# Two transfer batches a pair with buffers of their own, and another order in the first pair

**Profiler page.** One profiled execution on the slowest core, in us unless ns is written; L12 is line 12 of the kernel. 1 busy time (PEld: TensorE's weight loads), 2 busy tenths in 40 slices (PEclk: granted clock), 3 DMA queues, 4 the chain that ended last, 5 costly groups with the idle time before them and its releaser, 6 DMA issues.

```text
span 459.1 us, 7462 instructions
## 1 busy us (share of the span) xinstructions
PE 428.7 (93%) x2412; PEld 323.4 (70%) x2412; DVE 327.2 (71%) x609; ACT 228.9 (50%) x478; POOL 206.3 (45%) x177
## 2 busy tenths in 40 slices
PE   7899999994999799799899998999997999999997
PEld 6688887474766577476676675776765787788885
DVE  4998996366287867767668579677684851879886
ACT  4420104673275767856776677678763533053000
POOL 2120015555165758657667587586762004422000
PEclk9889999997599999999999999999998999999999
DMA  7915002000014667667777777777676986200010
GB/s 256 434 52 164 1 12 105 1 1 0 0 39 112 161 143 163 149 151 167 167 167 167 168 167 167 167 167 167 164 167 158 264 212 142 65 2 0 24 44 25
DMA packets 24592, 56.06 MB, mean 122 GB/s; under 512 B 7536, under 2 KB 10104, under 8 KB 24184
## 3 DMA queue, kind: packets, MB, share of 16 engines
q1 hardware_dynamic: 24568, 55.76, 47.2%
HBM read 13.79 MB, written 1.05 MB: 32 GB/s over the span
## 4 chain that ended last, share of the span: by engine, by line
PE 67%; SPq 13%; DVE 9%; ACT 6%; issue 3%; DMA 2%; ACTq 0%; DVEq 0%
SPq L393 13%; PE C L1101 11%; PE S L814 6%; PE S L816 6%; PE S L815 6%; PE S L1167 6%; PE S L1070 4%; PE S L1063 3%; PE S L1071 3%; PE S L1072 3%; ACT room L704 2%; PE S L912 2%; PE C L975 2%; PE S L937 1%; PE M L1019 1%
## 5 line engine op out<-in xcount | busy, mean ns | idle before, releaser
L704 ACT ACTIVATE room<-S,negmax 128x256 f32<-128x256 f32 (+7 forms) x128 | 94.3, 739 | 91.9 <-DVE negmax L1459 63.8
L1459 DVE TENSOR_REDUCE negmax<-S 128x1 f32<-128x640 f32 (+3 forms) x64 | 64.8, 1013 | 56.5 <-PE S L1075 56.4
L1449 DVE STREAM_TRANSPOSE room<-room 128x768 f32<-128x768 f32 (+4 forms) x96 | 92.4, 964 | 0.0
L1101 PE MATMUL C<-room,values 128*64 128x256 f32 (+3 forms) x608 | 69.0, 379 | 5.5 <-DMA room<-room 5.5
L1290 DVE SCALAR_TENSOR_TENSOR x<-S,wts,x 128x256 f32<-128x256 f32 x128 | 61.9, 484 | 8.5 <-PE S L816 4.6
L487 POOL TENSOR_TENSOR turned<-qT,cos_room 64x512 f32<-64x512 f32 x30 | 38.3, 1278 | 54.4 <-ACT swapped L661 53.8
L1101 PEld LDWEIGHTS C<-room,values 128*64 128x64 f32 x608 | 41.6, 140 | 29.9 <-issue 11.9
L814 PE MATMUL S<-whi,xhi 128*128 128x512 f32 x128 | 52.6, 411 | 0.2 <-DVE x L1290 0.2
L816 PE MATMUL S<-whi,xlo 128*128 128x512 f32 x128 | 51.8, 405 | 0.0
L815 PE MATMUL S<-wlo,xhi 128*128 128x512 f32 x128 | 51.7, 404 | 0.0
L1070 PE MATMUL S<-k_hi,q_hi 128*128 128x512 f32 (+3 forms) x128 | 48.2, 376 | 0.1
(11 more groups left out here) (195 smaller groups left out, 769.8 us busy)
## 6 DMA issues: line engine op xcount, KB each, us to landing
room<-room SPq DMA_DIRECT2D x384, 104.0 KB, 2.2
wq_room<-in_expert_w SPq DMA_DIRECT2D x8, 512.0 KB, 6.1
room<-in_W_qc SPq DMA_DIRECT2D x1, 2048.0 KB, 12.4
room<-in_W_o SPq DMA_DIRECT2D x1, 2048.0 KB, 17.6
x<-in_x SPq DMA_DIRECT2D x4, 256.0 KB, 3.5
wq_room<-in_W_qr SPq DMA_DIRECT2D x1, 1024.0 KB, 5.8
ctxT<-in_W_idx SPq DMA_DIRECT2D x1, 1024.0 KB, 4.8
out<-x SPq DMA_DIRECT2D x3, 256.0 KB, 2.1
```

What stands on the lines that cost most here:

```text
L704: act.activation(slots(stage[j])[:, :, h, at:at + w, :].rearrange("p a k n -> p k a n"), S[u % 3][:, from_col:from_col + w * P].rearrange( ...
L1101: mm = pe.matmul(cols[64 * h:64 * h + 64, t0:t0 + (count - 1) * out_step + 1:out_step, :], values[:, kt, :], blocks.rearrange("p a t n -> ...
L1449: dve.transpose(out=blocks, in_=blocks).then_inc(staged, 1)
L1459: dve.tensor_reduce(negmax[:, u % 3, h:h + 1], S[u % 3][:, 0:w], AX.X, ALU.max, negate=True).then_inc(negmax_ready, 1)
```

**Timings so far.**

| | before |
|---|---|
| time, median of three runs | 457.64 us (456.46 to 459.71) |
| profiled execution, its own time | 460.86 us |
| span of the profile | 459.1 us |
| TensorE busy | 428.7 us (93%) |
| VectorE busy | 327.2 us (71%) |
| ScalarE busy | 228.9 us (50%) |
| GpSimd busy | 206.3 us (45%) |
| granted TensorE clock, mean | 0.97 |
| share of the DMA engines taken by the hardware queue | 47.2% |
| chain that ended last | PE 67%, SPq 13%, DVE 9%, ACT 6%, issue 3%, DMA 2% |

**Reference program.**

```python
q_r, k_r = rope(cp @ W_qr), rope(x @ W_kr)
scores = einsum('bhqd,bhkd->bhqk', cat(q_c, q_r), cat(k_c, k_r)) * scale   # causal mask
probs = softmax(scores)
attn = einsum('bhqk,bhkd->bhqd', probs, v)
# sparse branch: top 8 rows of each of 8 gates, a small attention over them, its mean
sel = take_along_axis(x @ W_idx, top_k(x @ W_gate, 8))
io = mean(softmax(sel@W_sq @ (sel@W_sk).T / sqrt(ID)) @ (sel@W_sv) @ W_iout)
out = (attn + io) @ W_o
```

**Patch.** The batches of a pair become two: tiles 0, 1, 2, 3 and 7, and tiles 4, 5 and 6, each with a stage buffer and a target buffer of its own, of 18 blocks a head in place of 13. The units run 0 to 3, 7, 4, 5, 6. The transposes follow a table, the last two of a pair together in the next pair's first unit. The weighted sums go in three stretches, of at most two tiles a matmul. For the first pair, VectorE rotates the first half of both heads and GpSimd the second half, the low part of the keys is made ahead of the rotations, and all index steps move two units back. To make room, several small tiles lie over others, rotations work in place, and one tile is zeroed again near the end.

```diff
-GROUPS = ((0, 1, 2, 3), (4, 7), (5, 6))
-UNIT = [(qt, (0, 1)) for qt in GROUPS[0]] + [(qt, (h,)) for pair in GROUPS[1:] for qt in pair for h in range(2)]
+BATCH_TILES = ((0, 1, 2, 3, 7), (4, 5, 6))
+STRETCHES = ((0, (0, 1, 2, 3)), (0, (7,)), (1, (4, 5, 6)))
+UNIT = [(qt, (0, 1)) for qt in range(GT)] + [(qt, (h,)) for qt in (7, 4, 5, 6) for h in range(2)]
 UNITS = len(UNIT)
-BATCH = [0] * 4 + [1] * 4 + [2] * 4
-BATCHES = len(GROUPS)
+BATCHES = len(BATCH_TILES)
+BATCH = [[qt in tiles for tiles in BATCH_TILES].index(True) for qt, _ in UNIT]
+BATCH_AT = [BATCH.index(j) for j in range(BATCHES)]
+BATCH_END = [at + BATCH.count(j) for j, at in enumerate(BATCH_AT)]
 EXPS = 2 * NT
-BLOCKS = 13
-STEP = (3, 5, 6)
+BLOCKS = 18
 SLOT = 2 * BLOCKS * 32
 ROOM = 4 * SLOT
-TURN_LAG = 2
+TURN_AT = {0: (UNITS - 2, UNITS - 1), 2: (0,), 3: (1,), 4: (2,), 5: (3,), 6: (4, 5), 8: (6,), 9: (7,), 10: (8,), 11: (9,)}
...
 def place(j, qt):
-    return STEP[j] * qt if j == 0 else STEP[j] * GROUPS[j].index(qt)
-
-
-INDEX_AT = {"selected": 0, "sqkv": 1, "sscores": 2, "smean": 4, "sout": 5, "io": 6, "io_row": 7, "io_all": 8}
+    tiles = BATCH_TILES[j]
+    return sum(t + 1 for t in tiles[:tiles.index(qt)])
+
+
+INDEX_AT = {"selected": 2, "sqkv": 3, "sscores": 4, "smean": 6, "sout": 7, "io": 8, "io_row": 9, "io_all": 10}
...
         probs_base = base()
-        room = sb("room", [P, (BATCHES + 2) * ROOM])
+        room = sb("room", [P, 2 * BATCHES * ROOM])
         stage = [room[:, j * ROOM:(j + 1) * ROOM] for j in range(BATCHES)]
-        pT = [room[:, (BATCHES + i) * ROOM:(BATCHES + i + 1) * ROOM] for i in range(2)]
+        pT = [room[:, (BATCHES + j) * ROOM:(BATCHES + j + 1) * ROOM] for j in range(BATCHES)]
...
         q_hi = sb_over("q_hi", [P, 2, BANK], whi_base + 2 * T * 4)
         q_lo = sb_over("q_lo", [P, 2, BANK], whi_base + 3 * T * 4)
-        e_hi = sb("e_hi", [P, 2, P], F32R)
-        e_lo = sb("e_lo", [P, 2, P], F32R)
+        e_hi = sb_over("e_hi", [P, 2, P], wkv_base)
+        e_lo = sb_over("e_lo", [P, 2, P], wstack_base)
...
-        rwide = sb("rwide", [P, GT, 2, 64])
+        rwide = sb_over("rwide", [P, GT, 2, 64], wcp_base, F32)
         rT = sb("rT", [P, 2, BANK])
         ident = sb("ident", [P, P])
         identb = sb("identb", [P, P], BF16)
         causal = sb("causal", [P, P], BF16)
-        ones = sb("ones", [P, P])
+        ones = sb_over("ones", [P, P], hot_base, F32)
...
-
-                src, dst = stage[j], pT[(parity + j) % 2]
+            def spread_keys(j):
+
+                src, dst = stage[j], pT[j]
                 for turn in range(4):
                     for b in range(4):
                         s = (b + turn) % 4
                         sp.dma_start(dst[32 * s:32 * s + 32, b * SLOT:(b + 1) * SLOT],
                                      src[32 * b:32 * b + 32, s * SLOT:(s + 1) * SLOT]).then_inc(landed[j], 16)
-            def body(g, parity):
+            def body(g):
                 first = isinstance(g, int) and g == 0
-                for j in range(BATCHES):
-                    sp.wait_ge(staged, UNITS * g + 4 * (j + 1))
-                    if j == 0 and not first:
-                        sp.wait_ge(middle_done, g)
-                    if j == 1:
-                        sp.wait_ge(c_full, cr.n if first else c_group(g - 1, 1) + 1)
-                    if j == 2:
-                        sp.wait_ge(c_full, c_group(g, 0) + 1)
-                    spread_keys(g, parity, j)
+                sp.wait_ge(staged, UNITS * g + BATCH_END[0])
+                if not first:
+                    sp.wait_ge(outer_done, g)
+                spread_keys(0)
+                sp.wait_ge(staged, UNITS * g + BATCH_END[1])
+                sp.wait_ge(c_full, cr.n if first else c_group(g - 1, 1) + 1)
+                spread_keys(1)
             for g in range(PAIRS - 1):
-                body(g, g % 2)
+                body(g)
             sp.wait_ge(wslo_ready, PAIRS)
             for c in range(CHUNKS):
                 sp.dma_start(wraw[:, c, :, :], a["expert_w"][:, c, :, :]).then_inc(wexp_again[c], 16)
-            body(PAIRS - 1, 1)
+            body(PAIRS - 1)
             out_v = out.rearrange("(t p) n -> p t n", p=P)
             for i in range(4):
                 use = c_use(("bias", 1, i))
...
                 parts = swapped_parts[KV:P, :]
-                pool.tensor_tensor(turned, dst, cosT[:, cols], ALU.mult).then_inc(pool_step, 1)
+                pool.tensor_tensor(dst, dst, cosT[:, cols], ALU.mult).then_inc(pool_step, 1)
                 pool.tensor_tensor(parts, parts, sinT[:, cols], ALU.mult).then_inc(pool_step, 1)
                 pool.wait_ge(pool_step, step_base + 2 + 2 * n)
-                pool.tensor_tensor(dst, turned, parts, ALU.add).then_inc(roped, 1)
+                pool.tensor_tensor(dst, dst, parts, ALU.add).then_inc(roped, 1)
                 pool.wait_ge(roped, n + 1)
...
-                use = yr.use(("own", 0, half))
+            def own_rotate(h):
+
+                use = yr.use(("own", h, 1))
                 pool.wait_ge(use[2], use[3] + 1)
-                rotate(qT[KV:P, 0, BANK * half:BANK * (half + 1)], half, 2 + half, own_parts[0] if half else swapped[:, 0, :])
+                rotate(qT[KV:P, h, BANK:T], 1, 2 + h, own_parts[h])
             def edge_low(pair):
                 pool.wait_ge(ehi_ready, pair + 1)
...
             edge_low(0)
+            own_rotate(1)
             def body(g):
                 last = isinstance(g, int) and g == PAIRS - 1
...
             spread(2 * PAIRS - 1, 1)
+            pool.wait_ge(scores_ready, UNITS * (PAIRS - 1) + MERGED)
+            pool.memset(wstack[:, :, :].bitcast(U32), 0).then_inc(stack_zero, 1)
+            pool.wait_ge(landed[1], 256 * PAIRS)
             for c in range(CHUNKS):
-                if c % 2 == 0:
-                    pool.wait_ge(landed[1 + c // 2], 256 * PAIRS)
                 low_weights(pool, 1, c, wexp_again)
             for i in range(4):
                 low_activations(1, i)
...
                 for m in range(2):
+                    if (m, half) == (1, 1):
+                        act.wait_ge(roped, 2)
+                        act.copy(k_hi[:, :], keysT[:, :]).then_inc(khi_ready, 1)
                     bank, full, free, prior = yr.use(("latent_q", m, half))
...
-                    act.copy(k_hi[:, :], keysT[:, :]).then_inc(khi_ready, 1)
-            drain(t_use(("values",)), values[:, :, :], lambda b: b[:, :].rearrange("p (t n) -> p t n", t=NT),
-                  scale=1.0 / SCALE)
+                    drain(t_use(("values",)), values[:, :, :], lambda b: b[:, :].rearrange("p (t n) -> p t n", t=NT),
+                          scale=1.0 / SCALE)
             def edge_high(pair, n):
-                act.wait_ge(roped, n)
                 if isinstance(pair, int) and pair == 0:
-                    act.wait_ge(own_roped, 1)
+                    act.wait_ge(own_roped, 2)
+                else:
+                    act.wait_ge(roped, n)
                 act.copy(e_hi[:, :, :], qT[:, :, BANK - P:BANK]).then_inc(ehi_ready, 1)
-            edge_high(0, 3)
+            edge_high(0, None)
             def exponential(u, h):
                 qt, heads = UNIT[u]
...
                     act.wait_ge(negmax_ready, UNITS * g + u + 1)
-                    if u % 4 == 0 and not first:
+                    if u in BATCH_AT and not first:
...
                         h = HIGH_AT[u]
                         if first:
-                            act.wait_ge([roped, own_roped][h], [4, 2][h])
+                            act.wait_ge(roped, 3 + h)
...
-            def weigh(g, parity, j):
-
+            def weigh(g, s):
+
+                j, tiles = STRETCHES[s]
                 pe.wait_ge(landed[j], 256 * (g + 1))
-                if j < 2:
-                    pe.wait_ge(c_free, c_group(g, j))
-                tiles = GROUPS[j]
+                if s < 2:
+                    pe.wait_ge(c_free, c_group(g, s))
                 cols = C[:, :].rearrange("p (t n) -> p t n", t=GT)
                 for kt in range(max(tiles) + 1):
-                    qts = [qt for qt in tiles if qt >= kt]
-                    first_at, count = place(j, qts[0]) + kt, len(qts)
-                    step = STEP[j] if count > 1 else 1
-                    out_step = (qts[1] - qts[0]) if count > 1 else 1
-                    t0 = qts[0] % GT
-                    for h in range(2):
-                        blocks = slots(pT[(parity + j) % 2])[:, :, h, first_at:first_at + (count - 1) * step + 1:step, :]
-                        mm = pe.matmul(cols[64 * h:64 * h + 64, t0:t0 + (count - 1) * out_step + 1:out_step, :],
-                                       values[:, kt, :], blocks.rearrange("p a t n -> p t a n"),
-                                       start=(kt == 0), stop=(kt == max(tiles)))
-                mm.then_inc(middle_done if j == 1 else c_full, 1)
-
+                    for pair in (tiles[0:2], tiles[2:4]):
```

(138 more changed lines are left out.)

**Outcome.** The edit saved 0.86% of the run time.

| | before | after |
|---|---|---|
| time, median of 11 runs | 458.34 us (456.46 to 460.58) | 454.7 us (452.44 to 456.7) |
| ratio, 95% interval | | 0.9914 (0.9892 to 0.9936) |
| profiled execution, its own time | 460.86 us | 456.7 us |
| span of the profile | 459.1 us | 455.0 us |
| TensorE busy | 428.7 us (93%) | 426.0 us (94%) |

The account below looks back on a forecast made before the run. The prediction took the issuing of copies to pace each pair from the second on, with TensorE close behind and taking over after the change. 457.6 - 8 + 1.5 - 4 = 447 us, range 440 to 454.

Parts of the forecast that it names:

- 8 us back from the copy queue: Pairs from the second on: issuing 32 copies a pair instead of 48 takes the queue off the path, saving 8 us.
- 1.5 us lost to more matmuls: Weighted sums: the same columns cut into more matmuls cost 0.2 us a pair, 1.5 us in all.
- 4 us back in the first pair: First pair: index step two units later and first-half rotations done first let score tiles fill TensorE's hole, saving 4 us.
- two things press at once: From the second pair on: issuing 48 copies takes 30.7 us of a 30.8 us pair and paces it, TensorE close behind.
- The half microsecond: Five pairs outside the first and last stretches: each was to get back half a microsecond once the copy queue was relieved.
- 2.5 us in the third pair and 3 us at the end: Stretches where the copy queue had fallen behind: about 2.5 us back in the first, 3 us in the last.
- The strongest rival: ScalarE's seventh unit waits 2 us in seven pairs for the staged buffer, first pair gains nothing: about 465 us; slower, 0.06.
- a hole of 5.18 us: First pair: TensorE stood 5.18 us for index rows that VectorE copied only behind all its rotations.

**Why the prediction was wrong.**

The forecast was 447 us, from the kernel's 457.6 us by three terms: 8 us back from the copy queue, 1.5 us lost to more matmuls, 4 us back in the first pair. It came out at 454.7 us.

**Main cause of the outcome.** The gain comes from the first pair, and the batches give more than half of it back. With the first pair's part alone the kernel took 448.2 us against 459.0 us, 10.8 us less; the whole change takes 454.7 us, 6.5 us more than that part. The loss is in the steady pairs, which take 32.1 us in the new order of units and 30.7 us in the old, since TensorE stands longer for ScalarE to empty its bank. By the two profiled executions pairs two to seven are 7.5 us longer with the batches than without them (193.7 for 186.2 us), and the second pair starts 1.3 us later; the stretch behind the seventh pair is 3.0 us shorter. So the batches, forecast to gain 6.5 us (8 less 1.5), cost about as much. That the kernel became faster at all, as forecast, is luck: the first pair gave 10.8 us in place of 4 us and covered the loss.

**The step that failed: "two things press at once", so that TensorE takes over at a shorter pair once the queue is relieved.** 48 issues of 0.64 us make 30.7 us, and a pair took 30.8 us; I took the agreement for a cause. With half of the copies left out of the kernel before, a pair still took 30.7 us. TensorE was busy 29.4 us of it and waited 1.2 us for ScalarE, and that already was the whole pair. The half microsecond I had counted back in each of five pairs did not exist. The queue did cost something, in stalls: with half of the copies the kernel took 452.2 us, 6.8 us less than before. The forecast's 2.5 us in the third pair and 3 us at the end were of this kind, and the changed kernel has 2.7 us of them from the eighth pair on. Its third pair is 1.3 us shorter than before (32.15 us for 33.44 us), but this need not be a gain of the batches: with the first pair's part alone that pair already took 31.6 us.

**The step that was missing: the new order of the units.** I priced the cut into more matmuls at 0.2 us a pair, and TensorE's busy time did rise by 0.27 us. But I did not follow the bank M through the new order. Each query product, which makes a part of the next pair's queries, goes through this one bank, and ScalarE copies it out before the next may start. The product behind unit 7 (a unit is one score tile of one or two heads) waits until ScalarE has copied out the product behind unit 5. Before, two units of tile 7 lay between them, 2.9 us of matmuls (262.32 to 265.27), and ScalarE's way to the copy was short, exponentials of 640 columns in 0.80 us. After, the two units between are of tile 4, 2.1 us (256.60 to 258.7), and ScalarE first has the 1024 columns of tile 7 to do, in 1.12 us, behind VectorE's maximum of the same columns, 1.22 us in place of 0.82 us. That is 0.8 us less cover and 0.7 us more way, against 0.5 us that had been to spare (ScalarE's copies ended at 264.76, the next product began at 265.27). So TensorE stands 0.9 us where it had not stood at all. The two transposes on end in the first unit push the next maximum back by 1.0 us (5.6 us behind the pair's start in place of 4.6 us), and the other wait, for ScalarE's copy of the sums, rose from 0.8 to 1.1 us. 0.27 + 0.9 + 0.3 us are the 1.47 us by which a pair grew. For the first of these waits there is a trial: with that product one unit earlier and half of the copies away, a pair took 31.6 us in place of 32.1 us. With all copies it stayed at 32.1 us, because TensorE then waited 0.8 us for the first batch to land. For the transposes there is one too: with each of them two units behind its exponentials again, the other wait fell to 0.5 us and a pair took 31.8 us. No run has both, so how the 1.47 us divide over the order of units and the table of transposes is not fully shown.

**The strongest rival, named in the prediction, did not happen either.** It was that ScalarE stands at its seventh unit for the second batch to land, 12.5 us behind the last transposes, and that the time is about 465 us. The landing came 2.2 us before ScalarE got there (257.60 and 259.77). The chain of waits of the changed kernel runs through those copies all the same; with half of them left out the time was 454.7 us as before, and the pair 32.1 us. The trouble with the steady pairs was real, but its mechanism was another: TensorE waits for the bank, 0.9 and 1.1 us a pair.

**The first pair: the hole was worth what was forecast, and what came with it was left out.** The 4 us were put on a hole of 5.18 us that the next score tiles fill. With this part alone the kernel gained 10.8 us by the medians and 9.9 us in the profiled executions (spans of 459.1 and 449.2 us), and the traces divide these 9.9 us. The first pair starts 0.8 us earlier and is 7.1 us shorter, pairs two to seven are 2.3 us shorter, and the rest is 0.3 us longer. Windows rows of the first pair, before the change and with this part alone:

```profile
104.33:148.97 44.64, 38.15 (x170) 28.18 (x171) 26.41 (x37) 20.64 (x49) 21.17 (x17) 0.81 0.16 39
```

```profile
103.55:141.11 37.56, 35.37 (x172) 26.24 (x172) 20.75 (x33) 22.59 (x51) 27.58 (x23) 0.86 0.20 47
```

Of the 7.1 us, 4.3 us are idle time of TensorE that went (2.2 us for 6.5 us), which is the forecast's 4 us. The other 2.8 us are busy time, for about as many matmuls, at a mean granted clock of 0.86 for 0.81. This term was not in the forecast, nor was the earlier start or the gain in the later pairs.

TensorE's clock in detail: before, it fell in the hole (0.82 from 104.33 to 110.31 us) and then stood at half (0.50, the 1.2 GHz level) until 125.00 us. The index step, a step of the sparse branch with 32 matmuls of 8 columns, took 6.99 us there. With the whole change the step took 4.3 us (105.49 to 109.80 us) at a granted clock of 0.83, without any hole ahead of it, and the clock fell behind it:

```profile
110.31:125.00 14.69, 14.69 (x54) 11.89 (x55) 2.63 (x7) 2.84 (x11) 2.53 (x2) 0.50 0.00 0
```

```profile
105.49:109.65 4.16, 4.16 (x35) 4.16 (x33) 0.96 (x1) 2.86 (x11) 3.92 (x5) 0.84 0.00 0
109.65:115.80 6.15, 6.15 (x20) 4.57 (x20) 1.90 (x3) 2.17 (x6) 3.73 (x3) 0.55 0.00 0
```

The Trainium skill ("TensorE: Matmul & The Clock Gate", section "What's actually happening") has the array throttled by default and released by activity. The traces agree with it in part: the clock fell during the 5.18 us of idleness. But it stayed at half for 14.69 us in which the profile counts TensorE busy throughout, and after the change it fell with no idle time at all ahead of it. So the hole is not all that lowers the clock here, and what else does was not tried. In the whole change the clock came out lower again than with this part alone, 0.83 for 0.86 over the first pair. That is one execution of each: with the whole change and half of the later copies left out, the first pair had 0.87 and took 38.6 us in place of 40.0 us.

The earlier start goes with VectorE's rotations: two of them and the keys' low part took 10.5 us before (99.44 to 109.93), next to GpSimd's rotations, and 5.3 us after (95.55 to 100.88), ahead of them. Of the 2.3 us in pairs two to seven, 1.8 us are in pair three, where the kernel before stalled; why the stall goes with an earlier start was not tried.

**What to carry to other kernels.**

That two resources give the same period is no proof that either sets it: leave half of the suspected work out and see whether the period moves, which here took one run for the kernel before and one for the kernel after. When the order of tiles changes, follow every single-buffered bank from its product over its copy to the next product, with the durations of the new neighbours; the cover between them, and not the engine's total, decides. And time the parts of a change apart: one of these two was worth 10.8 us, and the other cost 6.5 us. When a hole on TensorE is to be filled, read the granted clock around it too: here 4.3 us of idle time and 2.8 us of busy time went together.

**What the runs showed of the hardware that was not expected.**

VectorE's operations with two inputs in SBUF, the cores' on-chip memory, took about twice as long, up to 2.6 times, while GpSimd ran such operations too. The rows of VectorE in the kernel before, the same rotation of 64 by 512 while GpSimd rotated the other head (timeline):

```profile
99.44 1.30 DVE L1382 TENSOR_TENSOR room<-qT,cos_room 64x512 f32<-64x512 f32 x1 [3.10 <-ACT swapped L661]
100.65 1.76 DVE L1383 TENSOR_TENSOR swapped<-swapped,sinT 64x512 f32<-64x512 f32 x1
102.45 1.73 DVE L1385 TENSOR_TENSOR qT<-room,swapped 64x512 f32<-64x512 f32 x1
104.22 2.18 DVE L1391 TENSOR_TENSOR k_lo<-keysT,k_hi 128x1024 fp32r<-128x1024 f32 x1
...
109.24 0.69 DVE L1385 TENSOR_TENSOR qT<-room 64x512 f32<-64x512 f32 x1
```

And in the kernel after, with GpSimd idle until 100.89 us:

```profile
95.55 1.22 DVE L1385 TENSOR_TENSOR k_lo<-keysT,k_hi 128x1024 fp32r<-128x1024 f32 x1
96.81 0.69 DVE L1392 TENSOR_TENSOR qT<-qT,cos_room 64x512 f32<-64x512 f32 x1
97.42 0.68 DVE L1393 TENSOR_TENSOR swapped<-swapped,sinT 64x512 f32<-64x512 f32 x1
```

The same kind of operation takes 0.69 us against 1.30 to 1.76 us, and the keys' low part 1.22 us against 2.18 us. The last row of the kernel before, at 109.24 us, stands behind GpSimd's last operation (it ended at 108.65 us) and takes 0.69 us in the same kernel. The Trainium skill ("SBUF — State Buffer", section "SBUF: two separate sides") says that such an operation of VectorE and one of GpSimd that reads SBUF share a port pair under an exclusive lock, so that one waits for the other. The trace agrees as far as it goes: VectorE's rows of 1.3 to 1.8 us would be its own 0.69 us and a part of GpSimd's 1.3 us. GpSimd's rows there were stretched too, up to 2.12 us from 1.27 us.

The weighted sums lost next to nothing by narrower matmuls: 76 records of mostly 256 columns and more took 8.44 us a pair, 108 of 128 or 256 columns 8.48 us. Their weight loads, 5.05 us before and 6.45 us after, ran beside them. TensorE's busy time over the whole pair rose by 0.27 us, and no single line shows the rest of that.
